# A graph layer with two layer norms: the row sum of z from sums taken in the edge stage

### Which function is being tuned?

```python
gate = silu(edge_attr @ W1.T + b1) @ W2.T + b2            # per edge, 48 wide
gate = gate + sum(emb[z[src]] * (emb[z[dst]] @ adaptW.T))   # one number per edge
msg = gate * x[dst] * (cw * node_vec[dst])                  # cw: cosine cutoff of the edge weight
agg = segment_sum(msg, src); tot = segment_sum(node_vec[dst], src)
h = x + agg / clip(tot, 1e-8)
y = (h - mean(h)) / sqrt(var(h) + 1e-5) * gamma + beta
out = layernorm(x + y)                                      # no gamma, no beta
```

### Which lines change?

Each row of `sums` has 50 columns in place of 49; the new one adds up, for each message, the row sum of the message weighted by gamma less its mean. The same weighted row sum is made for each row of x (`project`, `xg`). In the dense stage the row sum of y is then formed from these numbers: the new column over the total, plus `xg`, times the first norm's scale. The reduction over y is gone, and the matmuls with the row mean come before those with y. The splits of the gamma product (GA) and of the last scaling (OC) move rows to VectorE, the ring of gathered chunks (TG) shrinks from 12 to 9, `tri` becomes bf16, and the loads of x pieces wait for the clears of `sums` from the first piece on.

```diff
-TG = 12
+TG = 9
-S = H + 1
+S = H + 2
+XP = 9
-OC = 14
+OC = 10
-GA = 11
+GA = 8
...
-        tri = carve(C * P)
+        tri = carve(C * P, BF16)
...
+                if k == 0:
+                    sp.wait_ge(s_zero, 16 * CLEARS)
                 if k == FREE_PIECE:
-                    sp.wait_ge(s_zero, 16 * CLEARS)
                     sp.wait_ge(s_set, SET_TOTAL)
...
+            link(V.reduce_sum(bsum[:, :, :], gam[:, :, :], axis=AX_X))
+            link(V.scalar_tensor_tensor(p_gc, bsum[:, :, :].broadcast_to([P, 1, H]), -1.0 / H, gam[:, :, :], ALU.mult, ALU.add))
...
+            def project(lo, n, m, part, done=None):
+
+                if part == 0:
+                    dve.wait_ge(s_xd, n + 1)
+                    dve.wait_ge(s_mv, done)
+                    if m > n:
+                        dve.wait_ge(s_xg, 2 * m)
+                    V.tensor_tensor(p_gx, xc[:, bass.ds(lo, XP), :], p_gc.broadcast_to([P, XP, H]), ALU.mult).then_inc(s_gx, 1)
+                elif part == 1:
+                    dve.wait_ge(s_gx, 2 * m + 1)
+                    V.reduce_sum(xg[:, bass.ds(lo, XP), :], p_gx, axis=AX_X).then_inc(s_xg, 1)
+                elif part == 2:
+                    dve.wait_ge(s_xg, 2 * m + 1)
+                    V.tensor_tensor(p_gx[:, 0:CJ - XP, :], xc[:, bass.ds(lo + XP, CJ - XP), :],
+                                    p_gc.broadcast_to([P, CJ - XP, H]), ALU.mult).then_inc(s_gx, 1)
+                else:
+                    dve.wait_ge(s_gx, 2 * m + 2)
+                    V.reduce_sum(xg[:, bass.ds(lo + XP, CJ - XP), :], p_gx[:, 0:CJ - XP, :], axis=AX_X).then_inc(s_xg, 1)
...
                 select(c, f, 0)
+                if held:
+                    project(n * CJ, n, n, 0, c)
                 compare(c, f, 0)
+                if held:
+                    project(n * CJ, n, n, 1)
                 select(c, f, 1)
+                if held:
+                    project(n * CJ, n, n, 2)
...
+                if held:
+                    project(n * CJ, n, n, 3)
...
                 dve.wait_ge(s_m1, c + 1)
+                if held:
+                    dve.wait_ge(s_xg, 2 * (n + 1))
+                if f >= 1:
+                    dve.wait_ge(s_mv, c)
+                V.tensor_tensor(p_gx[:, 0:C, :], msg[:, :, :], p_gc.broadcast_to([P, C, H]), ALU.mult).then_inc(s_gm, 1)
                 V.reduce_sum(p_ms, msg[:, :, :], axis=AX_X).then_inc(s_m2, 1)
...
+                dve.wait_ge(s_gm, c + 1)
+                V.reduce_sum(rhs[:, :, H + 1:S], p_gx[:, 0:C, :], axis=AX_X).then_inc(s_mv, 1)
...
+            for i in range(2):
+                for part in range(4):
+                    project(XLOOP + i * CJ, NCH - PEEL, NCH - PEEL + i, part, NCH)
...
-                    V.reduce_sum(vsum[h][:, :, :], y_t[q], axis=AX_X).then_inc(s_vs, 1)
+
+                    dve.wait_ge(s_rt, n + (b - a))
+                    V.tensor_tensor(p_vr[:, a * CJ:b * CJ, :], agg_all[:, (r + a) * CJ:(r + b) * CJ, H + 1:S],
+                                    p_rt[h][:, a * CJ:b * CJ, :], ALU.mult).then_inc(s_vr, b - a)
+                    dve.wait_ge(s_vr, n + (b - a))
...
+                    V.tensor_tensor(p_vx[h][:, a * CJ:b * CJ, :], xg[:, bass.ds(j, (b - a) * CJ), :],
+                                    p_vr[:, a * CJ:b * CJ, :], ALU.add).then_inc(s_vx, b - a)
...
+                if on(2):
+                    k, q, h, i = n - 2, (f - 2) % TRING, (f - 2) // 2 % 2, (f - 2) % 2
+                    dve.wait_ge(s_rs, n - 1)
+                    dve.wait_ge(s_vx, k + 1)
+                    if f - 2 >= TRING:
+                        dve.wait_ge(s_z, k - (TRING - 1))
+                    V.tensor_tensor(vsum[q], p_vx[h][:, i * CJ:(i + 1) * CJ, :], rs[f % 2][:, 0:CJ, :],
+                                    ALU.mult).then_inc(s_vs, 1)
...
+                pe.wait_ge(s_vs, k + 1)
+                pe.sem_inc(s_pe, 1)
+                for a, b in SPLIT:
+                    mm(row_z(w, a, b), mean_w[:, :], vsum[q][:, a:b, :].broadcast_to([P, b - a, H]), start=False, stop=False)
                 pe.wait_ge(s_v, k + 1)
                 pe.wait_ge(s_vd, k + 1)
                 pe.sem_inc(s_pe, 1)
                 for a, b in SPLIT:
-                    last = mm(row_z(w, a, b), identf[:, :], y_t[q][:, a:b, :], start=False, stop=False)
-                last.then_inc(s_pv, 1)
-                pe.wait_ge(s_vs, k + 1)
-                pe.sem_inc(s_pe, 1)
-                for a, b in SPLIT:
-                    last = mm(row_z(w, a, b), mean_w[:, :], vsum[h][:, a:b, :].broadcast_to([P, b - a, H]), start=False, stop=True)
+                    last = mm(row_z(w, a, b), identf[:, :], y_t[q][:, a:b, :], start=False, stop=True)
                 last.then_inc(s_z, 1)
```

More of the change, by code:

```diff
@@ L74 @@
 SET_PHASE = 10
-SET_VTS = 42
-SET_TOTAL = 48
+SET_VTS = 44
+SET_TOTAL = 50
 TRAIL = 9
 FIRST = 13
-OC = 14
+OC = 10
 OC_END = (8, 0)
-GA = 11
+GA = 8
 ZRING = 3
@@ L164, in gnn_resnorm @@
         xsum = carve3(2 * CJ, 1)
+        xg_at = at[0]
+        xg = carve3(XJ, 1)
         srcf, trash, cw, zcol = carve(NT), carve(NT), carve(NT), carve(NT)
         zdiff = carve3(ZK, ZW, BF16)
-        tri = carve(C * P)
+        tri = carve(C * P, BF16)
         ident = carve(P, BF16)
@@ L185, in gnn_resnorm @@
         sq = carve3(2 * CJ, H)
+        vsum = [carve3(CJ, 1) for _ in range(TRING)]
+        assert at[0] <= xg_at
         gam = sb("gam", [P, 1, H], F32)
@@ L199, in gnn_resnorm @@
         bet_part = sb("bet_part", [P, 1, H], BF16)
-        vsum = [sb(f"vsum{n}", [P, CJ, 1], F32) for n in range(2)]
         ps = [ctx.enter_context(nc.psum_tensor(f"ps{n}", [P, 2, 512], F32)) for n in range(4)]
@@ L206, in gnn_resnorm @@
         p_agg = ps[2][:, 0, :]
-        p_xs = ps[2][:, 1, 0:CJ].rearrange("p (j k) -> p j k", k=1)
-        p_ms = ps[2][:, 1, 32:32 + C].rearrange("p (j k) -> p j k", k=1)
+        p_gx = ps[2][:, 1, 0:XP * H].rearrange("p (j k) -> p j k", k=H)
+        p_xs = ps[2][:, 1, XP * H:XP * H + CJ].rearrange("p (j k) -> p j k", k=1)
+        p_ms = ps[2][:, 1, XP * H + CJ:XP * H + CJ + C].rearrange("p (j k) -> p j k", k=1)
+        p_gc = ps[2][:, 1, 512 - H:512].rearrange("p (j k) -> p j k", k=H)
+        assert XP * H + CJ + C <= 512 - H
         p_look = [ps[3][:, n, :] for n in range(2)]
@@ L212, in gnn_resnorm @@
         p_rm = ps[ZRING][:, 0, 128:128 + 2 * CJ].rearrange("p (j k) -> p j k", k=1)
+        p_vr = ps[ZRING][:, 1, 64:64 + 2 * CJ].rearrange("p (j k) -> p j k", k=1)
+        p_vx = [ps[ZRING][:, 1, 128 + 64 * n:128 + 64 * n + 2 * CJ].rearrange("p (j k) -> p j k", k=1) for n in range(2)]
         p_rt = [ps[ZRING][:, n, 0:2 * CJ].rearrange("p (j k) -> p j k", k=1) for n in range(2)]
@@ L261, in gnn_resnorm @@
         s_xd = sem("s_xd")
+        s_gx = sem("s_gx")
+        s_xg = sem("s_xg")
+        s_gm = sem("s_gm")
+        s_mv = sem("s_mv")
         s_agg = [sem(f"s_agg{q}") for q in range(TRING)]
         s_out = [sem(f"s_out{q}") for q in range(TRING)]
-        s_rm, s_rt, s_t, s_y, s_q1, s_q2, s_ss, s_sd, s_rs, s_u, s_v, s_vs, s_pv, s_z, s_o, s_op = (
+        s_rm, s_rt, s_t, s_y, s_q1, s_q2, s_ss, s_sd, s_rs, s_u, s_v, s_vs, s_z, s_o, s_op = (
             sem(n) for n in ("s_rm", "s_rt", "s_t", "s_y", "s_q1", "s_q2", "s_ss", "s_sd", "s_rs", "s_u", "s_v", "s_vs",
-                             "s_pv", "s_z", "s_o", "s_op"))
+                             "s_z", "s_o", "s_op"))
         s_gam, s_vd = sem("s_gam"), sem("s_vd")
+        s_vr, s_vx = sem("s_vr"), sem("s_vx")
         block = ctx.enter_context(nc.Block())
@@ L704, in compare @@
                     last.then_inc(s_mask, 1)
+            def project(lo, n, m, part, done=None):
[15 more added lines that the diff above has]
+                    V.reduce_sum(xg[:, bass.ds(lo + XP, CJ - XP), :], p_gx[:, 0:CJ - XP, :], axis=AX_X).then_inc(s_xg, 1)
             def chunk(c, f, more=True):
                 r, w = f % RING, f % TG
+                held = f >= PEEL
+                n = c - PEEL
                 if more:
@@ L777, in turn_t @@
                         dve.wait_ge(s_rt, n)
-                    V.tensor_scalar(p_rm[:, a * CJ:b * CJ, :], agg_all[:, (r + a) * CJ:(r + b) * CJ, H:S], TOT_MIN, None,
+                    V.tensor_scalar(p_rm[:, a * CJ:b * CJ, :], agg_all[:, (r + a) * CJ:(r + b) * CJ, H:H + 1], TOT_MIN, None,
                                     ALU.max).then_inc(s_rm, b - a)
@@ L783, in turn_t @@
                     V.reciprocal(p_rt[h][:, a * CJ:b * CJ, :], p_rm[:, a * CJ:b * CJ, :]).then_inc(s_rt, b - a)
[L784 to L789, removed]
-                    V.reduce_sum(vsum[h][:, :, :], y_t[q], axis=AX_X).then_inc(s_vs, 1)
+                    dve.wait_ge(s_rt, n + (b - a))
+                    V.tensor_tensor(p_vr[:, a * CJ:b * CJ, :], agg_all[:, (r + a) * CJ:(r + b) * CJ, H + 1:S],
+                                    p_rt[h][:, a * CJ:b * CJ, :], ALU.mult).then_inc(s_vr, b - a)
+                    dve.wait_ge(s_vr, n + (b - a))
```

(19 more changed lines are left out.)

### What does the profiler show before the change?

The page is one execution under the profiler, slowest core; times in us unless marked ns, Lnnn a source line. Parts: engine busy times, 40 slices in busy tenths (PEclk is TensorE's granted clock), DMA queues, the critical chain, the costliest instruction groups (busy, mean ns, idle before and its releaser), DMA issues. The chain is left out here.

```text
span 881.0 us, 13548 instructions
## 1 busy us (share of the span) xinstructions
PE 645.9 (73%) x3490; PEld 506.4 (57%) x3490; DVE 612.0 (69%) x2092; ACT 484.4 (55%) x1404; POOL 724.3 (82%) x544
## 2 busy tenths in 40 slices
PE   0667866677886856788756785768409999999996
PEld 0557865666775755677655684758205444544453
DVE  5574966666676666667555563656348999999995
ACT  0545644454455445445443452433117999999997
POOL 7777888888888888888888878877659999999993
PEclk9986667666667588666665556566659999999999
DMA  7996544444444444444443444342253555554532
GB/s 247 416 406 169 105 85 87 76 75 72 86 86 86 86 77 73 73 85 87 85 86 51 85 71 65 52 69 15 10 158 115 187 182 182 181 182 170 186 114 114
DMA packets 76096, 106.47 MB, mean 121 GB/s; under 512 B 36978, under 2 KB 55938, under 8 KB 74242
## 3 DMA queue, kind: packets, MB, share of 16 engines
q1 hardware_dynamic: 40416, 94.75, 32.1%
q0 software_dynamic: 34496, 9.96, 15.6%
q10 hardware_dynamic: 1122, 1.04, 0.4%
HBM read 61.92 MB, written 43.79 MB: 120 GB/s over the span
## 5 line engine op out<-in xcount | busy, mean ns | idle before, releaser
L442 POOL DMA_INDIRECT sums<-arena x196 | 313.9, 1602 | 71.3 <-issue 57.9
L428 POOL DMA_INDIRECT arena<-in_table,arena x196 | 193.0, 984 | 59.7 <-issue 50.9
L912 PE MATMUL ps<-arena 128*128 128x196 bf16 x784 | 129.3, 354 | 93.5 <-ACT arena L500 93.3
L925 PEld LDWEIGHTS ps<-arena 128*128 128x128 f32 x980 | 172.4, 267 | 12.3 <-DVE arena L754 3.6
L912 PEld LDWEIGHTS ps<-arena 128*128 128x128 bf16 x784 | 107.7, 142 | 107.4 <-ACT arena L500 99.8
L925 PE MATMUL ps<-arena 128*128 128x49 f32 x980 | 166.0, 343 | 3.5 <-DVE arena L754 3.5
L500 ACT ACTIVATE arena<-arena 128x512 bf16<-128x512 int32 x196 | 129.7, 712 | 26.4 <-DMA arena<-in_attr 14.0
L565 ACT ACTIVATE arena<-ps,rs 128x48 f32<-128x48 f32 x624 | 125.4, 376 | 0.2 <-DVE arena L846 0.2
L507 ACT ACTIVATE arena<-ps,arena 128x512 bf16<-128x512 f32 x49 | 33.6, 686 | 152.5 <-PE ps L870 152.5
L700 DVE SCALAR_TENSOR_TENSOR arena<-arena 128x128 f32<-128x128 int32 x196 | 99.8, 546 | 0.0
L683 DVE SCALAR_TENSOR_TENSOR ps<-arena,ps 128x196 f32<-128x196 f32 x196 | 74.6, 421 | 33.8 <-PE ps L912 33.6
(11 more groups left out here) (105 smaller groups left out, 1095.8 us busy)
## 6 DMA issues: line engine op xcount, KB each, us to landing
sums<-xc SPq DMA_DIRECT2D x14, 1372.0 KB
out<-arena SPq DMA_DIRECT2D x45, 408.0 KB, 2.4
xc<-in_x SPq DMA_DIRECT2D x44, 408.0 KB, 4.5
arena<-in_src_row SPq DMA_DIRECT2D x49, 256.0 KB, 3.3
arena<-sums SPq DMA_DIRECT2D x45, 220.5 KB, 2.7
arena<-sums SPq DMA_DIRECT2D x45, 196.0 KB, 2.5
arena<-in_attr SPq DMA_DIRECT2D x49, 80.0 KB, 4.0
arena<-in_table,arena POOLq DMA_INDIRECT x196, 4.0
```

The costliest lines, as they stand in the source:

```text
L428: pool.indirect_dma_start(tg[r][:, t, :], None, table, bass.IndirectOffsetOnAxis(ap=cols[:, g:g + 1], axis=0)).then_inc(s_tg[r], 16)
L442: pool.indirect_dma_start(sums, bass.IndirectOffsetOnAxis(ap=idx[r][:, t:t + 1], axis=0), agg[q][:, t, :], None, compute_op=ALU.add).then_ ...
L912: last = mm(p_look[g][:, b * ZW:(b + 1) * ZW], above[f % 2][:, k, t * P:(t + 1) * P], zdiff[:, k, :], start=(k == 0), stop=(k == ZK - 1))
L925: last = mm(p_agg[:, k * S:(k + 1) * S], mk[:, o:o + P], rhs[:, t, :], start=(t == k), stop=(t == C - 1))
```

### How fast was the old version?

| | before |
|---|---|
| time, median of 3 runs | 882.14 us (882.13 to 883.32) |
| the profiled execution: time, span | 882.79 us, 881.0 us |
| mean granted TensorE clock | 0.756 |
| busy over the span: PE, DVE, ACT, POOL | 73%, 69%, 55%, 82% |
| the edge stage ends, the first dense operation of DVE starts | 646.51 us |
| first scatter | 69.06 us |

### What did the forecast say?

The prediction took GpSimd's scatters to bound the edge stage and four nearly full engines the dense stage; 1.5 us lost in the edge stage and 8 us gained in the dense stage gave -6.5 us, 876 us (866 to 887).

### Did it help?

Slower: a run takes 0.52% more time than it did.

| | before | after |
|---|---|---|
| time, median (lowest to highest) of 9 runs each, taken together | 882.38 us (881.96 to 883.32) | 886.67 us (884.40 to 891.38) |
| ratio, 95% interval | | 1.0052 (1.0039 to 1.0065) |
| the profiled execution: time, span | 882.79 us, 881.0 us | 890.81 us, 889.1 us |
| first scatter; last scatter starts | 69.06; 640.2 us | 70.10; 642.4 us |
| first dense product (`y_t` written); last | 647.05; 855.29 us | 649.52; 864.01 us |

The change is slower by 0.52%.

What follows compares the result with a forecast made beforehand.

Steps and rivals of the forecast that it cites:

- the edge stage would take the additional work of VectorE for almost nothing: Edge stage: 3.0 us more VectorE work per chunk fits into 4.0 us free; 1.5 us put on the stage.
- VectorE drops from 4.7 to about 4.5 us a tile: Dense stage: VectorE loses the row sum, takes on rows and small operations, and falls from 4.7 to about 4.5 us.
- The saving: Dense stage, VectorE: the row sum of y goes, 973 ns a tile.
- The three small operations: Dense stage, VectorE: three small operations added, some 0.4 us a tile.
- The additional rows of the gamma product and of the last scaling: Dense stage, VectorE: 144 more elements of gamma product and 192 more of last scaling, some 0.35 us.
- a relief of all four engines: Dense stage: TensorE, VectorE, ScalarE and GpSimd all over 96% busy, so only relieving all four shortens the 4.7 us tile.
- TensorE would hold a tile near 4.53 us: Dense stage: TensorE's matmuls stay the same; it and VectorE were expected to hold the tile near 4.53 us.
- The gain of 8 us: Dense stage: 46 tiles near 4.53 us gain about 8 us.
- The strongest way to the other side: Edge stage: chunks take 12.3 us for 11.8, 44 lose 22 us against 8 gained: 896 us; slower by over 0.2%: 0.20.

### Why was the prediction wrong?

The time was to fall from 882 to 876 us and rose to 886.7 us. The main cause: in the dense stage VectorE does not get less to do but more. Counted from the start of an operation to the start of the next, one reduction, worth 1.77 us in two tiles, goes; what stands in its place and the rows moved to VectorE cost 1.96 us. The change also brings a new order: VectorE's gamma product at the end of its turn, the matmuls with y last. With the old order put back, two tiles take 9.48 us for 9.29 us before, and from the first to the last product (VectorE's first large operation on a tile, which writes `y_t`) it is 210.98 us for 208.24. The new order adds waits, and in the profile of the change two tiles take 9.66 us, and the 45 tiles from first to last product 214.5 us.

- That the edge stage would take the additional work of VectorE for almost nothing was right. VectorE went from 132 to 175 us busy in the 200 us from 200 to 400 us, 2.5 us for each of 17 chunks where 3.0 us were reckoned, and the scatters kept their pace, 68 in the 200 us from 300 to 500 us. In the five experiments with the changed edge stage the first product started at 645.0 to 648.1 us, and in two traces with the old edge stage at 645.3 and 647.0 us.
- The reckoning that VectorE drops from 4.7 to about 4.5 us a tile is the step that failed. The saving was taken as the duration of the reduction, 0.97 us, but it gives back only the distance to the next start, 0.885 us. The three small operations were put at 0.4 us a tile and cost 0.36 + 0.22 = 0.58 us. The first two, each on the 34 elements of two tiles, need the result just made on the same engine: they started 0.10 and 0.16 us after its end, where neighbours that don't depend on each other start 0.08 us before the end, so 0.42 us of durations cost 0.71 us. With those two left out, the changed kernel with the old order fell from 886.2 to 874.9 us: they cost 11 us. The additional rows of the gamma product and of the last scaling were put at 0.35 us and the two operations got 0.41 us longer: 0.35 us is the rows, which cost just that when moved alone, and some 0.05 us is a gamma product that runs longer in the changed kernel, 444 for 394 ns on its old rows, for a reason that stays open. A sum of -0.22 us became +0.10 us.
- That moved rows cost VectorE time, and that this comes back from the other engines only where they are the limit, was half seen: a relief of all four engines was asked for, and VectorE got none. Put alone into the kernel before, the moved rows made it 894.6 us, 12 us slower.
- That the new order could cost anything was not considered. With the moved rows given back but the new order kept the kernel still took 886.4 us: the product of a tile waits for the matmuls with y of four tiles earlier, which now come last, 9.3 us in 32 tiles. With the old order but the moved rows it took 886.2 us. Either limit holds the time by itself; with both put back it took 883.5 us, ratio 1.0005 (0.9995 to 1.0015). There GpSimd is full again and VectorE is not, so the rest of the change, the small operations too, costs no time that can be measured as long as VectorE is not the limit.
- That TensorE would hold a tile near 4.53 us was too high: where VectorE let it, a tile took 4.46 us. The gain of 8 us was also reckoned from a tile of 4.7 us, where 4.65 us is measured; at 4.53 us it would have been 5.5 us. A gain of 8 us was there (874.9 us), but only without the two small operations that the row sum needs.
- The strongest way to the other side, 896 us by chunks of the edge stage that take longer, was put in the wrong stage: VectorE's additional work there did not slow a chunk.

What stays open: the runs of the change spread over 7 us (884.4 to 891.4) where those of before, taken with them, spread over 1.4, and only one of them, at 890.8, has a trace. In it the dense stage began 1.4 us or more later than in any other trace of the changed edge stage; where the others lie apart was not looked at. With the moved rows given back and the new order kept, 4 of 9 runs lie at 889 to 892 us, as 2 of 9 of the change do; of the 24 runs with the old order and the changed edge stage none lies over 887 us. So these long runs came with the new order alone, but what is longer in them was not compared. A split of the rows between the old and the new one was not run either.

### What carries over to other kernels?

Where an engine runs without a gap, count an operation by the distance from its start to the next one's start, and count what replaces it in the same way: here two tiny operations that each need the result just before them cost 0.71 us for 0.42 us of durations. When work is moved from one full engine to another, move it only as far as the receiver has really been relieved, and move it in a step of its own. A new order of operations also decides when a buffer comes free; look for who waits for the operation that is now last.

### What did the runs show of the hardware?

A VectorE product of 17 elements a partition with both operands in SBUF took 1.51 us in place of 0.18 us while GpSimd ran a product on SBUF, and ended when that ended; with one operand in PSUM it ran beside it. The kernel keeps gamma and the reciprocals of the totals in PSUM. In the changed kernel with this product taken straight from `xg` in SBUF, the whole took 36 us more (922.3 for 886.7 us), though two operations ahead of it were left out. The Trainium skill, page "SBUF — State Buffer", section "Who interferes with whom", says that a VectorE instruction with two SBUF inputs contends with a GpSimd instruction that reads SBUF; the trace agrees, with the 1.51 us against 0.18 us.

On VectorE an addition of 34 elements that needs the product just before it started 0.38 to 0.39 us after that one's start, whose duration was 0.22 us, with 0.16 us of the gap shown as idle. In three other such pairs of the changed kernel the gap was smaller, 0.04 to 0.10 us from the end of one to the start of the next. Neighbours that don't depend on each other overlapped by about 0.1 us.
